# Attention scores on TensorE: the products of two heads in one alternating group

## The diff under test

`scores`, called in every step, becomes `score_pair`, called in even steps. It issues four products: the first 128 queries of head n from the lower 64 rows into bank 0, those of head n + 1 from the upper 64 rows into bank 1, and then the second 128 queries of both. It waits until head n - 1 is masked, where head n waited for head n - 2 and head n + 1 for head n - 1.

```diff
-            def scores(b, par, n):
+            def score_pair(b, par, n):
+
                 if n == 0:
                     pe.wait_ge(q_stacked, STACK * b + STACK - Q_POOL)
                     pe.wait_ge(k_stacked, STACK * b + STACK - K_POOL)
                     pe.wait_ge(q_stacked_pool, Q_POOL)
                     pe.wait_ge(k_stacked_pool, K_POOL)
-                pe.wait_ge(masked, HEADS * b + n + 1)
-                rows64, i = slice(64 * (n % 2), 64 * (n % 2) + 64), n // 2 % 4 * KC + n // 8
+                pe.wait_ge(masked, HEADS * b + n + 2)
+                i = n // 2 % 4 * KC + n // 8
                 for t in range(QT):
-                    ins = pe.matmul(ps_S[n % 2][:, t * S:(t + 1) * S], q_stack[par][rows64, i, t * P:(t + 1) * P],
-                                    k_stack[par][rows64, i, :], start=True, stop=True)
-                ins.then_inc(s_full, 1)
+                    for h in range(2):
+                        rows64 = slice(64 * h, 64 * h + 64)
+                        ins = pe.matmul(ps_S[h][:, t * S:(t + 1) * S], q_stack[par][rows64, i, t * P:(t + 1) * P],
+                                        k_stack[par][rows64, i, :], start=True, stop=True)
+                        if t == QT - 1:
+                            ins.then_inc(s_full, 1)
...
                 for n in range(STEPS):
-                    if now:
-                        scores(b, par, n)
+                    if now and n % 2 == 0:
+                        score_pair(b, par, n)
```

## The program it belongs to

```python
def _L0_xattn_ref(q, k, v, v_mask, Wq, Wk, Wv):
    ...
    wq = (q @ Wq).reshape(b, sq, HEADS, DEPTH).transpose(0, 2, 1, 3)
    wk = (k @ Wk).reshape(b, sk, HEADS, DEPTH).transpose(0, 2, 1, 3)
    wv = (v @ Wv).reshape(b, sk, HEADS, DEPTH).transpose(0, 2, 1, 3)
    scores = jnp.einsum('bhqd,bhkd->bhqk', wq, wk) / jnp.sqrt(jnp.asarray(DEPTH, jnp.float32))
    ...
    probs = jax.nn.softmax(scores, axis=-1)
    out = jnp.einsum('bhqk,bhkd->bhqd', probs, wv)
    return out.transpose(0, 2, 1, 3).reshape(b, sq, LATENT)
x = x + jnp.tanh(g_xattn[0]) * _L0_xattn_ref(_layernorm(x, axis=-1), ctx_1024, ctx_1024, mask_BxS2_ik0, ...)
x = x + jnp.tanh(g_ffn[0]) * _L0_ffn_ref(_layernorm(x, axis=-1), ...)
```

## Where the time went without the edit

| What | Value |
| --- | --- |
| time, median of 3 runs | 547.92 us (544.53 to 548.3) |
| span of the profiled execution (its own time is not listed apart from it) | 543.2 us |
| TensorE products (PE) | 506.5 us, 93% of the span |
| TensorE weight loads (PEld) | 342.1 us, 63% |
| VectorE (DVE) | 285.0 us, 52% |
| ScalarE (ACT) | 236.6 us, 44% |
| GpSimd (POOL) | 175.5 us, 32% |
| score products, line 990 | 256 of them, 64.7 us busy |

### Its profile

How to read it: one execution, slowest core, us unless ns; L and a number is a source line. 1 busy time by engine, 2 the same in 40 slices (tenths; PEclk the granted TensorE clock), 3 DMA queues, 4 the chain that set the end, 5 groups by cost and what they waited for, 6 DMA issues and landing times. The chain is left out here.

```text
span 543.2 us, 10046 instructions
## 1 busy us (share of the span) xinstructions
PE 506.5 (93%) x2722; PEld 342.1 (63%) x2723; DVE 285.0 (52%) x934; ACT 236.6 (44%) x522; POOL 175.5 (32%) x237
## 2 busy tenths in 40 slices
PE   7599999999999999999969999999999999999980
PEld 5476777777677777766757556556656655655560
DVE  4076777878787878797690323322322332332230
ACT  2067777777877787885100222222222222222220
POOL 5320111111111202010183055455445545545422
PEclk9779999999999999999986999999999999999996
DMA  6979797979799897900101023223222222322311
GB/s 165 154 190 151 165 139 211 130 214 129 208 134 224 118 220 97 214 20 21 40 0 30 19 40 48 48 39 47 49 39 41 46 48 39 48 48 39 47 23 19
DMA packets 37415, 50.24 MB, mean 93 GB/s; under 512 B 4944, under 2 KB 24016, under 8 KB 37392
## 3 DMA queue, kind: packets, MB, share of 16 engines
q1 hardware_dynamic: 24752, 34.23, 33.2%
q0 software_dynamic: 7824, 11.15, 12.9%
q10 hardware_dynamic: 4816, 4.59, 2.9%
HBM read 23.73 MB, written 9.44 MB: 61 GB/s over the span
## 5 line engine op out<-in xcount | busy, mean ns | idle before, releaser
L1136 PE MATMUL bank<-w_sb,rowsT 128*128 x312 | 147.3, 595 | 0.8 <-ACT rowsT L613 0.7
L535 ACT ACTIVATE probs<-probs,neg_max 128x256 f32<-128x256 f32 x256 | 114.9, 504 | 3.1 <-DVE neg_max L696 2.2
L696 DVE CUSTOM_DVE_ANT_0 probs<-bank,penalty 128x256 f32<-128x256 f32 x256 | 97.5, 419 | 30.7 <-PE bank L990 24.5
L893 DVE TENSOR_TENSOR hid<-bank,sig 128x512 f32<-128x512 f32 x39 | 27.0, 692 | 150.7 <-ACT sig L605 150.7
L462 POOL DMA_INDIRECT out_rows<-y,scatter_col x39 | 62.2, 1594 | 72.8 <-DVE y L900 68.4
L613 ACT ACTIVATE rowsT<-bank 128x256 f32<-128x256 f32 x39 | 15.0, 384 | 159.6 <-PE bank L1126 159.6
L1136 PEld LDWEIGHTS bank<-w_sb,rowsT 128*128 128x128 f32 x312 | 55.5, 190 | 43.2 <-issue 41.7
L1002 PE MATMUL bank<-ident,probs 128*128 128x128 f32 x512 | 80.1, 280 | 0.0
L1152 PE MATMUL bank<-w_sb,hidT 128*128 x312 | 73.7, 380 | 0.9 <-ACT hidT L609 0.9
L990 PE MATMUL bank<-k_stack,q_stack 64*128 64x256 f32 x256 | 64.7, 336 | 7.9 <-DMA q_stack<-q_parts 7.9
L1002 PEld LDWEIGHTS bank<-ident,probs 128*128 128x128 f32 x512 | 59.4, 143 | 19.9 <-issue 13.2
(11 more groups left out here) (137 smaller groups left out, 532.0 us busy)
## 6 DMA issues: line engine op xcount, KB each, us to landing
w_sb<-in_L_ffn_W SPq DMA_DIRECT2D x24, 512.0 KB, 7.0
q_stack<-q_parts SPq DMA_DIRECT2D x62, 128.0 KB, 5.0
k_stack<-k_parts SPq DMA_DIRECT2D x60, 128.0 KB, 5.3
out_rows<-x_res SPq DMA_DIRECT2D x8, 256.0 KB, 3.9
xn_rows<-xn_b SPq DMA_DIRECT2D x8, 256.0 KB, 5.4
c_in<-in_ctx ACTq DMA_DIRECT2D x7, 256.0 KB, 3.0
x_in<-in_x ACTq DMA_DIRECT2D x7, 256.0 KB, 6.7
mask_in<-in_mask_BxS_ik ACTq DMA_DIRECT2D x7, 128.0 KB, 6.9
```

Source lines behind the costliest of these rows:

```text
L535: ins = act.activation(probs[:, n % NSM, t, :], probs[:, n % NSM, t, :], ACT.Exp, bias=neg_max[:, n % NSM, t:t + 1], scale=-1.0)
L696: ins = dve.tensor_tensor_reduce(out=probs[:, n % NSM, t, :], in0=ps_S[n % 2][:, t * S:(t + 1) * S], in1=penalty[b_par][:, t, :], scale=1. ...
L1136: ins = pe.matmul(dst[par][:, :], rowsT[:, par, k * P:(k + 1) * P], w[:, bass.ds(e * (KC * H) + k * H, H)], start=k == 0, stop=k == KC - 1)
```

## Expected

The prediction took TensorE to bound the full rounds: 19 us from fewer changes of product size plus 13 us from concurrency, 32 us at most, two thirds counted as 21 us, giving 527 us, with 8 chances in 10 for 514 to 545.

## On the chip

Slower: a run takes 0.8% more time than it did.

The change made the kernel slightly slower: 550.76 us (545.67 to 553.34, 20 runs) against 546.82 us (542.43 to 549.99, 20 runs) of the kernel before, ratio 1.008 with the 95% interval 1.0057 to 1.0104. The time lies above the stated range of 514 to 545 us, on the other side of the kernel before.

A forecast was written before the change was run, and what follows sets the result against it.

The forecast's parts named there:

- TensorE bound before: Full rounds of the kernel before: TensorE busy 28.00 us of 28, VectorE 22.33, ScalarE 21.51, DMA engines 87%.
- The size of TensorE's saving: Score products of two heads issued as one pair: 0.3 us plus 0.2 us a pair, together 32 us at most.
- changes between 128-row and 64-row products: Entering and leaving a head's score products: paid once for two heads, 0.3 us saved 64 times, 19 us.
- concurrency: Score products on disjoint halves of the rows run at once: another 0.2 us a pair, 13 us more.
- I count two thirds: Of 32 us at most, 21 us arrive; a round would fall to 24 us, near VectorE's 22.33 and the DMA engines' 24.4.
- The stricter wait: Before the score products: the pair waits for the mask of the head just before it, thinning the buffer between the engines.
- The case for a slower kernel: Score pairs: 0.1 us more for each of 128 switches, about 560 us; slower by over 1% had chance 0.11.
- first reason: Score products: switching halves drains the array each time, four times a pair instead of none inside a head.
- second reason: Score products: the stricter wait stops TensorE in the steps where VectorE gates the outputs; no separate size given.

## Looking back

### Why the prediction was wrong

The prediction had TensorE bound in the full rounds of the attention, a saving of 0.5 us for each of 64 pairs of heads (32 us), and two thirds of it arriving: 21 us, 527 us. The kernel after took 550.76 us against 546.82, 0.8% more. The main cause is that the saving was made but had nowhere to go. TensorE's work in a full round fell from 28.81 to 25.02 us, while an undisturbed round fell from 28.81 to only 28.56. The other 3.5 us became waits, 2.4 for VectorE's masks and 1.1 for the transfer that brings the next sequence's queries. That alone would leave, by the traces, a kernel some 2 us faster than before. What made it a loss is the clock: in three of six full rounds, and once in the last round of scores, TensorE's granted clock fell from 2.4 to 1.2 GHz for a while, just after TensorE had idled. The three rounds took 29.2 to 29.9 us, 3.1 us more together than three undisturbed ones, and the fourth stretch cost about 2 us, an estimate from the last rounds of the other traces (below). Together that is more than the 3.1 us by which the rounds of the kernel after are longer in the traces (with another 5.0 us ahead of the first score product, which are scatter).

**TensorE bound before: right.** With half of VectorE's probability copies and subtractions and half of the query rows left out of the kernel before, its round stayed at 28.81 us. (The prediction took a stretch of 28.00 us for a round; the round is 28.81 us long.)

**The size of TensorE's saving: right in sum, wrong in its parts.** It measured 0.47 us a pair against 0.5. But the prediction put 0.3 of it down to changes between 128-row and 64-row products and 0.2 to concurrency. It took the two products of a head to lie 0.11 us apart, by subtracting the longest duration (386 ns) from the group's 0.50 us; by the shortest (275 ns) they lie 0.22 apart and fill the group's 0.42. The group of four then takes 0.44 us in place of twice 0.42, so 0.4 us of the saving are products on the two halves of the rows running at once. With both products of one head issued before those of the other they still took 0.51 us together where no wait lay between. The Trainium skill's "TensorEngine Tiling (Array Packing)", Key Properties, has tiles on different rows working in parallel, and a drain when the tiling mode changes. The trace agrees with the first, with four products in 0.50 us. For the second, entering a 64-row group after four transposes cost 0 to 0.15 us more than entering a 128-row one (0.53 to 0.59 us from the transposes' start to the group, against 0.44 before the projections and 0.53 before the outputs), which bears it out only in part.

**"I count two thirds": the step that failed.** The prediction looked at the sums of a round, VectorE's 22.3 us and the transfers' 24.4, and took the round to be free down to there. Neither is a chain. The round has one: masks up to the eighth step, the query projection and its copy, the first transfer of the queries, and 10.9 us later the next round. In the kernel before, that last leg took 10.93 us as well, from the first transfer at 129.77 to the next round at 140.70. Its last transfer landed at 140.32, 0.38 us ahead, where TensorE starts 0.32 us after the landing when it does wait for it. Nothing of the change shortens this leg, and the row that shows it is no wait, so it stood in no list. With the transfers of the changed kernel halved in rows its round fell to 27.5 us and its time to 541.9; with only four of eight transfers and less work for VectorE, to 25.98 us and 532.95. So with both legs loosened 12 to 14 of the 21 us that the prediction counted arrive, and loosening the kernel before in the same places, by half of the rows and half of VectorE's copies, gave nothing.

**The stricter wait: named; its own share stays open.** The pair needs both score banks at once, so the mask of the head just before must be done one step earlier than it was. The waits are there: 2.4 us in a full round, and 4.7 us in the last round of scores, where the kernel before had none. What they cost by themselves is less clear. From its start to the last gate logits the last round took 2.2 us more than before (37.84 against 35.65 us); but with four of eight transfers left out and VectorE relieved it still had 4.5 us of such waits, no dip of the clock, and took 35.85 us, so about 2 us of the 2.2 are the clock. And when each head had its own wait again, and TensorE 1.6 us more to do in a round, the waits for masks fell from 19.0 to 7.8 us over the kernel and the time stayed at 551.5 us. No run takes the stricter wait away alone. "TensorEngine Tiling (Array Packing)" of the Trainium skill warns under PSUM Bottleneck that tiling speeds up TensorE but not the emptying of PSUM. The traces agree: VectorE worked 23.1 us in a round before and 23.8 after.

**The case for a slower kernel: wrong in its first reason.** Switching between the halves was to drain the array, four times a pair, at 0.1 us for each of 128 switches (four times in 64 pairs would be 256). The alternating pair shows no such cost: four products took 0.50 us, as two did. The second reason, TensorE stopped by the stricter wait, was there with 2.4 us a round, but such waits only used up the gain; a kernel slower than before took the clock as well, which that case did not have.

**What was not in the prediction at all: the clock.** It counted waits as lost gain at worst. After 1.17 us of idle time the first two steps of a round ran at a mean granted clock of 0.63 and took 4.62 in place of 3.04 us. With the idle time at the start of the rounds filled by products that nobody reads, no full round had a dip, all took 28.9 us, and the kernel took 548.4 us against 550.8, although it did more. The intervals of these two overlap (ratios of 1.0001 to 1.0085 and 1.0057 to 1.0104 to the kernel before), so the size of the clock's part is known from the traces alone.

### What to carry to other kernels

A saving on the bounding engine is worth no more than the slack of the next chain, and the sums of busy time do not show that slack: take from the trace, for each thing a stage needs, when it was ready and when it was used, above all for transfers that appear in no list of waits because they land 0.4 us ahead. When two products are joined so that they run at once, ask which buffers must now be free together, and whether their reader is a step ahead. And count idle time on TensorE as more than lost gain, since work that follows it may run at the lower clock.

### What the runs showed of the hardware

- Four 64-row products on the two halves of the rows, into two banks, took 0.50 us, as two on one half did. Their order in the program did not matter where no wait lay between them (0.51 us in blocks, 0.93 with a wait inside).
- The granted clock fell from 2.4 to 1.2 GHz at the start of three of six full rounds of the kernel after: once after 3.12 us of idle time and twice after 1.17 us, with idle stretches of 0.3 to 0.9 us in the steps ahead of it. After 0.84, 1.08 and 1.21 us it did not fall, and neither did it after the single 1.17 us that the kernel before idles ahead of its first full round.
- Halving the rows of eight transfers shortened the path from the first issue to use from 10.9 to 10.0 us only, with the eight issues over 6.0 us (5.2 us at full size); leaving four of them out removed the wait.
